# Seven block products (Strassen) in place of eight for the keys and values of the prior rows

**Profile.** One profiled execution on the slowest core, in us unless ns is written; L12 is line 12 of the kernel. 1 busy time (PEld: TensorE's weight loads), 2 busy tenths in 40 slices (PEclk: granted clock), 3 DMA queues, 4 the chain that ended last, 5 costly groups with the idle time before them and its releaser, 6 DMA issues.

```text
span 1022.1 us, 15336 instructions; the slowest of 8 cores (1018.9 to 1022.1 us)
## 1 busy us (share of the span) xinstructions
PE 970.9 (95%) x6072; PEld 739.2 (72%) x6072; DVE 389.4 (38%) x690; ACT 476.3 (47%) x818; POOL 346.2 (34%) x307
## 2 busy tenths in 40 slices
PE   3968999999998889999999999999999999999998
PEld 2843344444442577898899899889889889989896
DVE  4578677778771267311120211111121121121214
ACT  4520777677768444643343343444344344333422
POOL 5520511111111342343453444434434344344410
PEclk9985799999999899999999999999999999999999
DMA  6148023213300120033214223222321321322000
GB/s 200 52 118 180 5 41 61 53 26 65 82 28 2 52 62 1 11 124 124 74 50 125 84 65 100 94 93 62 114 84 52 124 83 44 123 93 73 1 1 21
DMA packets 41374, 72.77 MB, mean 71 GB/s; under 512 B 5686, under 2 KB 10998, under 8 KB 41303
## 3 DMA queue, kind: packets, MB, share of 16 engines
q1 hardware_dynamic: 41303, 71.78, 24.8%
HBM read 67.11 MB, written 4.46 MB: 70 GB/s over the span
## 4 chain that ended last, share of the span: by engine, by line
PE 62%; DVE 3%; ACT 1%; issue 1%; ACTq 0%; DVEq 0%
PE bank L1482 30%; PE bank L1469 13%; PE bank L1507 4%; PE bank L1543 4%; PE bank L1149 2%; PE bank L1533 1%; PE bank L1519 1%; PE bank L1530 1%; PE bank L1753 1%; PE bank L1520 1%; PE bank L1531 1%; ACT mid_xT_hi L1028 0%; DVE mid_xT_lo L1081 0%; DVE X L1089 0%; PE bank L1137 0%
## 5 line engine op out<-in xcount | busy, mean ns | idle before, releaser
L747 DVE TENSOR_REDUCE att_max<-bank 128x1 f32<-128x640 f32 (+7 forms) x176 | 176.2, 1027 | 48.9 <-PE bank L787 46.1
L710 ACT ACTIVATE att_exp<-bank 128x512 f32<-128x512 f32 x288 | 161.5, 598 | 61.4 <-PE bank L808 57.3
L1482 PE MATMUL bank<-l_w_second,l_xT 128*128 128x512 f32 (+1 forms) x768 | 165.7, 369 | 0.0
L1482 PE MATMUL bank<-l_w_first,l_xT 128*128 128x512 f32 (+1 forms) x768 | 164.6, 368 | 0.0
L1288 ACT ACTIVATE l_prior_keys_values<-bank 128x512 f32<-128x512 f32 x96 | 57.5, 599 | 209.0 <-PE bank L1482 208.9
L947 POOL TENSOR_TENSOR l_w_first<-l_w_raw,l_w_first 128x512 fp32r<-128x512 f32 (+1 forms) x85 | 109.9, 1303 | 128.1 <-ACT l_w_first L940 128.1
L947 POOL TENSOR_TENSOR l_w_second<-l_w_raw,l_w_second 128x512 fp32r<-128x512 f32 x80 | 104.6, 1317 | 137.8 <-ACT l_w_second L940 137.8
L1482 PEld LDWEIGHTS bank<-l_w_first,l_xT 128*128 128x128 f32 x768 | 129.4, 189 | 21.8 <-issue 0.3
L1482 PEld LDWEIGHTS bank<-l_w_second,l_xT 128*128 128x128 f32 x768 | 129.1, 188 | 21.9
L1360 DVE TENSOR_TENSOR l_prior_keys_values<-l_prior_keys_values,l_k_scales 128x256 f32<-128x256 f32 x96 | 55.0, 574 | 235.9 <-ACT l_prior_keys_values L1288 235.9
L784 PE MATMUL bank<-att_KT,att_QT 96*128 96x512 bf16 (+3 forms) x384 | 108.8, 364 | 11.0 <-PEq L220 7.5
(11 more groups left out here) (215 smaller groups left out, 1167.7 us busy)
## 6 DMA issues: line engine op xcount, KB each, us to landing
l_w_raw<-in_L_weights SPq DMA_DIRECT2D x160, 256.0 KB, 2.9
l_decays<-in_decays SPq DMA_DIRECT2D x16, 512.0 KB, 4.4
query_parts<-att_exp SPq DMA_DIRECT2D x24, 128.0 KB, 2.4
att_QT<-query_parts SPq DMA_DIRECT2D x7, 384.0 KB, 6.0
att_exp<-in_L_attn_qkv SPq DMA_DIRECT2D x7, 256.0 KB, 8.1
att_QT<-query_parts SPq DMA_DIRECT2D x7, 256.0 KB, 6.1
att_QT<-query_parts SPq DMA_DIRECT2D x9, 128.0 KB, 9.2
X<-in_x SPq DMA_DIRECT2D x4, 256.0 KB, 4.5
```

Source lines behind the costliest of these rows:

```text
L710: nc.scalar.activation(E[:, U % RING, j, :], score_bank(i), ACT.Exp, scale=SCALE).then_inc(e_ready, 1)
L747: dve.tensor_reduce(mx[:, g % 2, heads[0]:heads[-1] + 1, q], columns(slot, q, len(heads), step), AX_X, ALU.max).then_inc(s_read, 1)
L1482: mm = pe.matmul(bank[:, width * m:width * (m + 1)], x[:, c, P * t:P * (t + 1)], weight[:, KV + c, at:at + width], start=(k == 0), stop=(k ...
```

**Timings so far.**

| | before |
|---|---|
| time, median of 3 runs | 1024.23 us (1024.15 to 1024.7) |
| profiled execution, own time | 1023.71 us |
| its span, slowest core | 1022.1 us |
| PE busy | 970.9 us, 95% |
| PE weight loads busy | 739.2 us |
| DVE, ACT, POOL busy | 389.4, 476.3, 346.2 us |
| PE busy from 485 to 900 us | 415.00 of 415.00 us, granted clock 1.00 |
| DVE, ACT, POOL busy in the same stretch | 71.11, 167.64, 175.61 us |
| start of the queries' product in two turns that follow each other | 624.10 and 660.98 us |

**Computes.**

```python
x = x + _L0_attn_ref(_layernorm(x), Wq, Wk, Wv, Wo)
x = x + _L0_ffn_ref(_layernorm(x), kernel, bias)
x = x + _L1_attn_ref(_layernorm(x), qkv_w, out_w, gate_w, norm_w)
x = x + _L1_ffn_ref(_layernorm(x), W, b, A, B, gate_w, gate_b)

def _L1_attn_ref(hidden_states, ...):          # 32 heads of 128
    qkv = jax.nn.silu(hidden_states @ qkv_w.T).reshape(b, s, h, 3, d)
    ...
    def step(kv, blk):
        cq, ck, cv = blk
        scores = einsum('bhnd,bhmd->bhnm', cq, ck) * diag_decay
        intra = einsum('bhnm,bhmd->bhnd', scores, cv)
        inter = einsum('bhnd,bhde->bhne', cq * q_decay, kv)
        return kv * block_decay + einsum('bhnd,bhne->bhde', ck * k_decay, cv), intra + inter
    ...
    gate = jax.nn.sigmoid(hidden_states @ gate_w.T)
    return gate * normed @ out_w.T
```

**Modification.** The prior tiles are taken in pairs (tile i and tile i+3), the 512 inputs and the two kinds of columns (keys, values) in halves, so that a pair's work is a product of 2 x 2 blocks by 2 x 2 blocks. It is made with seven block products of 6 matmuls, each 256 wide, in Winograd's form. The sums of rows are made once, by GpSimd, transposed and split; the sums of weights are made once a turn, by VectorE (in the first turn by GpSimd), and split as four more chunks. The seven results are added partly in PSUM, partly by VectorE and GpSimd, before Silu is applied. The low half of a weight lies where its raw value lay; weights of queries, gate and output now have one buffer, and their splits are ordered behind those of keys and values. In all turns but the last the own rows' products come ahead of the pairs; in the first turn the transposes of prior rows lie between them. The diff, cut to its core:

```diff
+def splits_of(g):
+    kv = [("kv", g + 1, j) for j in range(QUARTERS + SUMS if g + 1 < TURNS else KC + 1)]
+    qg = [("qg", g + 1, j) for j in range(KC if g + 1 < TURNS else 0)]
+    return kv + qg + [("out", max(g, 0), j) for j in range(HP if g else 0)]
...
+        self.rows = [low.sb(f"l1_rows{n}", [P, PAIRS, OPERANDS, HALF_KC * P], F32R) for n in range(2)]
+        self.own = [low.sb(f"l1_own{n}", [P, KC, OWN * P], F32R) for n in range(2)]
+        kv_hi = low.sb("l1_kv_first_hi", [P, QUARTERS + SUMS, DIM], F32R)
+        kv_sum_lo = low.raw_and_low("l1_kv_first_sum", SUMS)
+        kv_lo = high.raw_and_low("l1_kv_first", QUARTERS)
+        self.kv = [(kv_hi, kv_lo, kv_sum_lo)]
+        self.qg = (upper.sb("l1_qg_hi", [P, KC, DIM], F32R), high.raw_and_low("l1_qg", KC))
+        self.out = (upper.sb("l1_out_hi", [P, HP, DIM], F32R), high.raw_and_low("l1_out", HP))
...
+def sum_weights(eng, instructions, buf, turn):
+    quarter = [buf.raw(("kv", turn, j)) for j in range(QUARTERS)]
+    t = [buf.raw(("kv", turn, QUARTERS + j)) for j in range(SUMS)]
+    eng.wait_ge(buf.kv_in, 16 * QUARTERS * (turn + 1))
+    instructions.tensor_tensor(t[0], quarter[1], quarter[0], ALU.subtract).then_inc(buf.sums_made, 1)
+    instructions.tensor_tensor(t[1], quarter[3], quarter[1], ALU.subtract).then_inc(buf.sums_made, 1)
+    eng.wait_ge(buf.sums_made, SUMS * turn + 1)
+    instructions.tensor_tensor(t[2], quarter[3], t[0], ALU.subtract).then_inc(buf.sums_made, 1)
+    eng.wait_ge(buf.sums_made, SUMS * turn + 3)
+    instructions.tensor_tensor(t[3], quarter[2], t[2], ALU.subtract).then_inc(buf.sums_made, 1)
...
+    def sum_z(pool, i):
+        s = OWN + 2 * i
+        upper, lower = X[:, ROWS_ORDER[s], :], X[:, ROWS_ORDER[s + 1], :]
+        first, second = slice(0, DIM // 2), slice(DIM // 2, DIM)
+        one, two = sums[:, 0, :], sums[:, 1, :]
+        pool.wait_ge(z_normed, s + 2)
+        if i:
+            pool.wait_ge(z_turned, OWN + 4 * i)
+        n = 4 * i
+        nc.gpsimd.tensor_tensor(one[:, first], lower[:, first], lower[:, second], ALU.add).then_inc(z_summed, 1)
+        nc.gpsimd.tensor_tensor(two[:, first], upper[:, first], lower[:, first], ALU.subtract).then_inc(z_summed, 1)
+        pool.wait_ge(z_summed, n + 1)
+        nc.gpsimd.tensor_tensor(one[:, second], one[:, first], upper[:, first], ALU.subtract).then_inc(z_summed, 1)
+        pool.wait_ge(z_summed, n + 3)
+        nc.gpsimd.tensor_tensor(two[:, second], upper[:, second], one[:, second], ALU.subtract).then_inc(z_summed, 1)
...
+    ORDER = {g: [*OWN_PRODUCTS, *range(PAIRS)] for g in range(TURNS)}
+    ORDER[LAST] = [*range(PAIRS), QUERY, KEY, VALUE, GATE]
+    FIRST, SECOND, FIRST_AGAIN, THIRD = range(4)
+    IN_ALL, OWN_AT, BANK, FREE = {}, {}, {}, {}
+    last_use, turn_of_pairs = {}, 0
+    for g in range(TURNS):
+        own_bank = 1 - turn_of_pairs % 2
+        following = (own_bank, 1 - own_bank, 2, own_bank)
+        for what in ORDER[g]:
+            if what in OWN_PRODUCTS:
+                IN_ALL[g, what] = len(IN_ALL)
+                OWN_AT[g, what] = len(OWN_AT)
+                uses = [((g, what), following[[w for w in ORDER[g] if w in OWN_PRODUCTS].index(what)],
+                         ("taken", OWN_AT[g, what] + 1))]
+            else:
+                n = PAIRS * g + what
+                for part in (FIRST, SECOND, FIRST_AGAIN, THIRD):
+                    IN_ALL[g, what, part] = len(IN_ALL)
+                turn_of_pairs += 1
+                uses = [((g, what, FIRST), turn_of_pairs % 2, ("first", n + 1)),
+                        ((g, what, SECOND), 1 - turn_of_pairs % 2, ("combined", 4 * n + 2)),
+                        ((g, what, THIRD), 2, ("combined", 4 * n + 4))]
+                own_bank = 1 - turn_of_pairs % 2
+                following = (own_bank, 1 - own_bank, 2, own_bank)
+            for key, bank, release in uses:
+                BANK[key], FREE[key] = bank, last_use.get(bank)
+                last_use[bank] = release
...
+        def add_corner(g, i):
+            n = PAIRS * g + i
+            pool.wait_ge(combined, 4 * n + 2)
+            nc.gpsimd.tensor_tensor(kv[:, i, 1, 1, :], partial[:, 1, :], kept[:, n % 2, 1, :], ALU.add
+                                    ).then_inc(corner, 1)
...
+            if g < LAST:
+                split(4)
+                decay_queries(g)
+                split(2)
+                if g:
                     add_squares(g - 1)
+                add_corner(g, 0)
+                split(3)
+                add_corner(g, 1)
+                split(2)
+                add_corner(g, 2)
+                split(3)
...
+        def copy_first(g, i):
+            n = PAIRS * g + i
+            act.wait_ge(produced, product(g, i, FIRST))
+            if n >= 2:
+                act.wait_ge(corner, n - 1)
+            nc.scalar.copy(kept[:, n % 2, :, :], ps_ring[BANK[g, i, FIRST]].rearrange("p (a n) -> p a n", n=HALF)
+                           ).then_inc(copied, 1)
+        def take_first(g, i):
+            n = PAIRS * g + i
+            act.wait_ge(combined, 4 * n + 3)
+            nc.scalar.activation(kv[:, i, 0, 0, :], ps_ring[BANK[g, i, FIRST]][:, 0:HALF], ACT.Silu
+                                 ).then_inc(first_taken, 1)
+        def take_rest(g, i):
+            n = PAIRS * g + i
+            act.wait_ge(combined, 4 * n + 4)
+            act.wait_ge(corner, n + 1)
+            rest = kv[:, i, :, :, :].rearrange("p t a n -> p (t a n)")[:, HALF:4 * HALF]
+            nc.scalar.activation(rest, rest, ACT.Silu).then_inc(rest_taken, 1)
...
+            elif g < LAST:
+                take(g, QUERY)
+                take(g, GATE)
+                split(2)
+                take(g, KEY)
+                split(2)
+                square(g - 1)
+                take(g, VALUE)
+                high_y(g - 1)
+                split(2)
+                take_pair(0, 1, 1)
+                take_pair(1, 1, 1)
+                split(1)
+                take_pair(2, 1, 1)
+                split(1)
...
+        def combine(g, i):
+            n = PAIRS * g + i
+            once = kept[:, n % 2, 0, :]
+            bank = {part: ps_ring[BANK[g, i, part]] for part in (FIRST, SECOND, THIRD)}
+            dve.wait_ge(copied, n + 1)
+            dve.wait_ge(produced, product(g, i, SECOND))
+            if g:
+                dve.wait_ge(updated, PAIRS * (g - 1) + i + 1)
+            if n:
+                dve.wait_ge(combined, 4 * n)
+                dve.wait_ge(corner, n)
+            dve.tensor_tensor(partial[:, 0, :], bank[SECOND][:, 0:HALF], once, ALU.add).then_inc(combined, 1)
+            dve.wait_ge(combined, 4 * n + 1)
+            dve.tensor_tensor(partial[:, 1, :], bank[SECOND][:, HALF:2 * HALF], partial[:, 0, :], ALU.add
+                              ).then_inc(combined, 1)
+            dve.wait_ge(produced, product(g, i, FIRST_AGAIN))
+            dve.tensor_tensor(kv[:, i, 0, 1, :], bank[FIRST][:, HALF:2 * HALF], partial[:, 0, :], ALU.add
+                              ).then_inc(combined, 1)
+            dve.wait_ge(produced, product(g, i, THIRD))
+            dve.wait_ge(combined, 4 * n + 2)
+            dve.tensor_tensor(kv[:, i, 1, 0, :], bank[THIRD][:, 0:HALF], partial[:, 1, :], ALU.add
...
+        def one_of_seven(g, i, to, rows, weights, start, stop):
+            k = 0
+            for x, weight in passes(buf.rows, buf.parts(("kv", g, weights))[1:3]):
+                for c in range(HALF_KC):
+                    mm = pe.matmul(to, x[:, i, rows, P * c:P * (c + 1)], weight[:, HALF * c:HALF * (c + 1)],
+                                   start=(start and k == 0), stop=(stop and k == 3 * HALF_KC - 1),
+                                   skip_group_check=True)
+                    k += 1
+            return mm
+        def pair_product(g, i):
+            needs(g, i)
+            if g == 0:
+                pe.wait_ge(buf.rows_turned, OWN + 4 * (i + 1))
+            n = PAIRS * g + i
+            first = free((g, i, FIRST))
+            one_of_seven(g, i, first[:, 0:HALF], 0, 0, True, False)
+            one_of_seven(g, i, first[:, HALF:2 * HALF], 3, 4, False, False).then_inc(produced, 1)
+            second = free((g, i, SECOND))
+            one_of_seven(g, i, second[:, 0:HALF], 4, 6, True, True)
+            one_of_seven(g, i, second[:, HALF:2 * HALF], 5, 5, False, True).then_inc(produced, 1)
+            pe.wait_ge(copied, n + 1)
+            one_of_seven(g, i, first[:, 0:HALF], 1, 2, False, True)
+            one_of_seven(g, i, first[:, HALF:2 * HALF], 6, 3, False, True).then_inc(produced, 1)
+            third = free((g, i, THIRD))
+            one_of_seven(g, i, third[:, 0:HALF], 2, 7, True, True).then_inc(produced, 1)
...
+                    for v in {QUERY: (3, 4, 5), GATE: (6, 7, 8), KEY: (9, 10, 11), VALUE: (12, 13)}.get(what, ()):
+                        transpose_z(pe, v)
+                if g < LAST:
+                    if what == GATE and g:
```

(124 more changed lines are left out.)

532 lines of the change are left out of this document (301 added, 231 removed).

**Forecast.** TensorE was taken as the bound in the turns, without idle time from 485 to 900 us. Terms of -30 + 14 + 6 + 6 gave -4 us, leaned to -3 us: 1021 us, range 1010 to 1035 us.

**Effect.** Slower: a run takes 0.87% more time than it did.

| | before | after |
|---|---|---|
| time, median | 1024.32 us (5 runs) | 1033.49 us (5 runs) |
| ratio after/before | | 1.0087, 95% interval 1.0074 to 1.0100 |
| span of the profiled execution, slowest core | 1022.1 us | 1032.8 us |
| PE busy | 970.9 us | 958.6 us |
| DVE, ACT, POOL busy | 389.4, 476.3, 346.2 us | 555.6, 536.8, 474.7 us |

The kernel became slower by 0.87%, though TensorE is busy for 12.3 us less. In some executions of any of these kernels two or four cores were granted a lower clock than the others (among the five after it was the one of 1101.74 us); the ratios and the times of the experiments leave them out, but for the ratio of the first experiment, which counts one.

The account below looks back on a forecast made before the run.

Parts of the forecast that it names:

- The saving: Prior tile pairs on TensorE: seven block products save 0.62 us for each of 48 pairs, 30 us.
- The wait for the values' bank: Each turn's first block product: TensorE waits until ScalarE empties the bank, some 0.9 us in 15 turns, 14 us.
- The late low halves: Before the next queries: GpSimd splits their last weight chunk too late, 0.4 us in 14 turns, 6 us.
- The third term: First turn starts later: queries need both own tiles, 18 more transposes, busier ScalarE; an estimated 6 us.
- fit into the idle time of the other engines: Helper engines: sums of weights, 14 splits in place of 10 and other copies fit their idle time; no term added.
- The way to end slower that was named: Every turn: GpSimd and VectorE hinder each other, queries' weight split 1.2 us late, not 0.4; 1032 us; slower overall 0.32.

Follow-up runs that it names:

- the first experiment: Changed kernel with queries and values in the bank the last pair began in, gate in the other: 1019.95, 1021.24, 1021.78 us; ratio 0.9995 to the kernel before.

**Why the prediction was wrong.**

Forecast were 1021 us and a time 3 us lower; measured were 1033.5 us and 9.2 us more. The reckoning was 30 us saved on TensorE by seven block products in place of eight, 14 us lost to a PSUM bank that ScalarE must empty first, 6 us to low halves of the queries' weights that GpSimd makes too late in every turn, and 6 us to the first turn. It added these up as time of TensorE, which had no idle time in the turns.

- **The saving was right.** A pair of prior tiles takes about 5.05 us where two tiles took 5.6 to 5.7 us, 0.6 us for each of 48 pairs, some 29 us.
- **The wait for the values' bank was right.** It was read from the bank table: the first block product of a turn starts in the bank that ScalarE has still to empty. TensorE lost 1.0 us in each of 14 turns. With the own rows' values in the other bank, and nothing else changed, the kernel took 1020 to 1021.8 us in place of 1033.5 us, so 12 of the 14 us are shown by a run.
- **The late low halves were right in kind**: about 0.3 us in place of 0.4 us for each turn, some 4 to 5 us. This is read from the traces; no run took it away.
- **The third term is the step that failed.** The first turn and what lies ahead of it were put at 6 us, by an estimate from transposes and a busier ScalarE. They cost about 15.6 us on the slowest core: the second turn's queries start 13.7 us later (11.3 to 14.3 us on the others) although the three pairs ahead of them save 1.9 us. Foreseen in kind were that the queries need both own tiles (1.8 us measured), 18 more transposes (some 0.1 us each) and a busier ScalarE. Two places were not:
  - GpSimd got 19 us of work for the next turn within the first turn, none of it begun before 431.5 us. Since ScalarE waits in its own program for a sum that GpSimd does behind six low halves, TensorE stood still for 6.2 us. With that sum put first the wait only moved, to 5.1 us ahead of the next queries, and the kernel took 1032.8 us. With four low halves moved to VectorE besides, the wait for GpSimd was gone and the kernel took 1029.4 us, 4.1 us less than the changed kernel. That is less than hoped, as VectorE took 6.2 us for what I put at 2.8 us and TensorE then waited 2.1 us for VectorE.
  - In the layer ahead, four low halves in a row on GpSimd in place of two made two tiny VectorE operations take 1.18 us each in place of 0.16 us, and the wait of TensorE there grew from 1.8 to 3.85 us. With ScalarE's first high halves moved away from there, and so GpSimd's low halves, the operations took 0.16 us again, the wait was 1.8 us and the kernel took 1031.5 us, 1.9 us less.
  - Behind both waits the granted clock of TensorE was 0.50 and 0.53 for 5 to 6 us, which added 2.8 and 2.3 us. The reckoning had no clock in it.
- Behind this stood the step that the sums of weights, 14 splits in place of 10 and the other copies "fit into the idle time of the other engines", at no cost. It holds in the middle turns, where no wait beyond the two foreseen ones appeared. It fails in the first turn, which has neither the lead nor the order of the others.
- A pair's update takes 0.80 us where two of a tile took 0.72 us, and the values' product 3.0 us in place of 2.9 us; that is some 4 to 5 us over all turns that no term had. With it the terms come to 9 to 11 us more; measured were 9.2 us of time and 10.7 us of this core's span.
- The way to end slower that was named (VectorE and GpSimd hinder each other, the low halves come 1.2 us late in every turn, 1032 us) comes near the measured time by luck. The two did hinder each other in the turns: VectorE's scaling of the prior keys took 1.09 us on average, 0.55 us before. But TensorE waited for none of it, and the wait for the low halves stayed at 0.3 us.

The main cause of the outcome: TensorE was the bound, the seven products took some 29 us off it, and what came with them cost it more: 14 us of waits for one bank, 4 to 5 us for low halves, 4 to 5 us of longer updates and values' products, and 15.6 us in the first turn and the layer ahead, mostly waits and the half clock behind them. The saving itself is real: with the values in the other bank and the other two places eased, by the edits named above, the kernel took 1013.5 us, 0.9893 of the kernel before (0.9873 to 0.9912). How the 15.6 us divide among waits, clock and the 18 further transposes is read from one core's timeline; the two waits were tested singly, the clock never apart from the wait ahead of it, and with all three edits 20.0 of the some 38 us that were lost came back.

**What to carry to other kernels.**

When a change takes work off the engine that bounds the time and gives its helpers more, reckon the first round by itself. There the helpers have no lead, and before the second round can begin they must finish their whole list, whatever its order. Follow each bank from the engine that fills it to the next that starts in it; here a bank in which the next product started at once cost 1.0 us in every round, the emptying engine's reaction and its Silu of 0.60 us. Before moving a sum from GpSimd to VectorE, look whether both will have operands in SBUF at that time: here four sums took 6.2 us and not 2.8 us.

**What the runs showed of the hardware.**

- VectorE and GpSimd in turns. Four VectorE subtractions of 128x512 took 6.2 us beside GpSimd's, and 0.69 us each when alone; two scalings of 128x256 took 2.91 us beside GpSimd's low halves, and 0.74 us while GpSimd was idle, in the first turn of the same kernel; a scalar-tensor-tensor on 128x3 took 1.18 us in place of 0.16 us. Sums that read one operand from PSUM kept 0.42 us in all turns of the changed kernel, although GpSimd was busy for 258 of 415 us there. The Trainium skill, SBUF — State Buffer, "SBUF: two separate sides", says that a VectorE operation with two SBUF inputs and a GpSimd operation that reads SBUF exclude each other for a whole instruction; these numbers agree, and the 1.18 us show an operation of 0.16 us held for nearly the 1.28 us that a GpSimd operation takes.
- The clock behind a short wait differs from core to core. Behind a wait of 1.80 to 1.86 us at the same place the granted clock of the stretch from 366 to 380 us was 1.00 on seven cores of the kernel before and 0.88 on the eighth, and with the high halves moved 1.00 on five cores and 0.88 on three.
